# Moving the inverse root's refinement and the norm's shift from VectorE to GpSimd in the last stage

### Which function is being tuned?

```python
def _layernorm(x, axis=-1, eps=1e-05):
    m = jnp.mean(x, axis=axis, keepdims=True)
    v = jnp.var(x, axis=axis, keepdims=True)
    return (x - m) / jnp.sqrt(v + eps)

x = _layernorm(x + _L0_attn_ref(x, ...))
x = _layernorm(x + _L0_ffn_ref(x, ...))     # gate, up, silu, down on quantised x and h
```

### What does the change do?

The four instructions of the Newton step and the shift go from DVE to POOL, directly behind POOL's power, in the same step as the variance. On DVE the shift was one instruction with two operations; on POOL it is two instructions, so a group counts six links and not five. The waits for the earlier uses of scale and shift go with them, and the variance on DVE now waits for the group before to be finished.

```diff
@@ -107,7 +107,7 @@
 
 LAST_BANKS, LAST_FROM = 5, 2
 VAR_STEPS = 6
-LN_STEPS = 5
+LN_STEPS = 6
 
 
 class Turn:
@@ -1096,6 +1096,7 @@
                     return
                 e, cols = group
                 at = lambda k: e.quad(VAR_STEPS, k)
+                wait_after(dve, ln_step, e.quad(LN_STEPS))
                 g_bn, g_var, g_sums, g_d = bn[:, cols], var[:, cols], sums[:, cols], ln_d[:, cols]
                 if cols.start == 0:
                     dve.wait_ge(y_step, e.times(1, 1))
@@ -1111,29 +1112,6 @@
                 dve.wait_ge(var_step, at(5))
                 nc.vector.scalar_tensor_tensor(out=g_var, in0=g_d, scalar=0.25, in1=g_var,
                                                op0=ALU.mult, op1=ALU.add).then_inc(var_step, 1)
-
-            def inverse_std(n, alone):
-
-                group = norm_group(n, alone)
-                if not group:
-                    return
-                e, cols = group
-                sd, t, r = std[:, cols], ln_t[:, cols], rstd[:, cols]
-                def link(k, ins):
-                    ins.then_inc(ln_step, 1)
-                    dve.wait_ge(ln_step, e.quad(LN_STEPS, k))
-                dve.wait_ge(root_done, e.quad(1, 1))
-
-                if cols.start == 0:
-                    wait_after(dve, x1_done, e.times(1, -3))
-                if cols.stop == 8:
-                    wait_after(dve, o_done, e.back(8).times(1, -3))
-                link(1, nc.vector.tensor_tensor(t, sd, sd, ALU.mult))
-                link(2, nc.vector.tensor_tensor(t, t, var[:, cols], ALU.mult))
-                link(3, nc.vector.tensor_scalar(t, t, -0.5, 1.5, ALU.mult, ALU.add))
-                link(4, nc.vector.tensor_tensor(r, sd, t, ALU.mult))
-                nc.vector.scalar_tensor_tensor(out=shift[:, cols], in0=sums[:, cols], scalar=-0.5, in1=r,
-                                               op0=ALU.mult, op1=ALU.mult).then_inc(ln_step, 1)
 
             def residual1(n):
                 dve.wait_ge(proj_psum, n.times(1, 1))
@@ -1253,15 +1231,13 @@
             for n in range(4):
                 residual1(At(0, n))
             variance(At(0, 3), False)
-            inverse_std(At(0, 3), False)
             residual1(At(0, 4))
             invert_sums(At(0, G - 3))
             quantise_xh(At(0, 0))
             residual1(At(0, 5))
             quantise_xh(At(0, 1))
             run_straight(TILES, [
-                (2, residual1, 6), (3, lambda n: inverse_std(n, False), 4), (11, lambda n: inverse_std(n, True)),
-                (6, quantise_xh, 2), (8, quantise_last_h), (10, residual2),
+                (2, residual1, 6), (6, quantise_xh, 2), (8, quantise_last_h), (10, residual2),
                 (2, lambda n: variance(n, False), 4), (10, lambda n: variance(n, True)), (7, silu_up), (8, late_sums)])
 
 
@@ -1395,9 +1371,25 @@
             def inverse_root(n, alone):
                 if group := norm_group(n, alone):
                     e, cols = group
+                    sd, t, r, s = std[:, cols], ln_t[:, cols], rstd[:, cols], shift[:, cols]
+                    def link(k, ins):
+                        ins.then_inc(ln_step, 1)
+                        pool.wait_ge(ln_step, e.quad(LN_STEPS, k))
                     pool.wait_ge(var_step, e.quad(VAR_STEPS, VAR_STEPS))
                     wait_after(pool, ln_step, e.quad(LN_STEPS))
-                    nc.gpsimd.tensor_tensor(std[:, cols], var[:, cols], power[:, cols], ALU.pow).then_inc(root_done, 1)
+                    nc.gpsimd.tensor_tensor(sd, var[:, cols], power[:, cols], ALU.pow).then_inc(root_done, 1)
+                    pool.wait_ge(root_done, e.quad(1, 1))
+
+                    if cols.start == 0:
+                        wait_after(pool, x1_done, e.times(1, -3))
+                    if cols.stop == 8:
+                        wait_after(pool, o_done, e.back(8).times(1, -3))
+                    link(1, nc.gpsimd.tensor_tensor(t, sd, sd, ALU.mult))
+                    link(2, nc.gpsimd.tensor_tensor(t, t, var[:, cols], ALU.mult))
+                    link(3, nc.gpsimd.tensor_scalar(t, t, -0.5, 1.5, ALU.mult, ALU.add))
+                    link(4, nc.gpsimd.tensor_tensor(r, sd, t, ALU.mult))
+                    link(5, nc.gpsimd.tensor_tensor(s, sums[:, cols], r, ALU.mult))
+                    nc.gpsimd.tensor_scalar(s, s, -0.5, None, ALU.mult).then_inc(ln_step, 1)
 
             run_straight(TILES, [(6, round_x), (2, lambda n: inverse_root(n, False)), (10, lambda n: inverse_root(n, True)),
                                  (8, round_h), (8, late_job)])
```

### What does the profiler show before the change?

One profiled execution on the slowest core, in us unless ns is written; L12 is line 12 of the kernel. 1 busy time (PEld: TensorE's weight loads), 2 busy tenths in 40 slices (PEclk: granted clock), 3 DMA queues, 4 the chain that ended last, 5 costly groups with the idle time before them and its releaser, 6 DMA issues.

```text
span 3506.3 us, 69112 instructions
## 1 busy us (share of the span) xinstructions
PE 3377.0 (96%) x27752; PEld 1518.8 (43%) x27752; DVE 3217.4 (92%) x3531; ACT 2665.2 (76%) x4946; POOL 761.1 (22%) x871
## 2 busy tenths in 40 slices
PE   7959999999999999999999999999999999999997
PEld 4523333333333333333333333333333346676665
DVE  5758999999999999999999999999999949988887
ACT  5624888888888888888888888888888874444444
POOL 5730110101011001101010110011000016655554
PEclk9977999999999999999999999999999999999999
DMA  5431222222221222212122221122111112211110
GB/s 151 169 122 43 103 92 80 80 103 98 82 79 60 83 80 100 82 43 77 64 83 82 86 82 60 61 82 77 61 65 68 45 44 61 83 47 40 38 35 22
DMA packets 132972, 264.18 MB, mean 75 GB/s; under 512 B 30022, under 2 KB 84518, under 8 KB 114214
## 3 DMA queue, kind: packets, MB, share of 16 engines
q1 hardware_dynamic: 123436, 251.38, 20.6%
q10 hardware_dynamic: 9216, 8.39, 0.7%
HBM read 173.11 MB, written 84.93 MB: 74 GB/s over the span
## 4 chain that ended last, share of the span: by engine, by line
PE 88%; ACT 5%; issue 3%; DVE 3%; DMA 1%; POOL 1%; SPq 0%; ACTq 0%; POOLq 0%; DVEq 0%
PE ps L686 36%; PE ps L739 32%; PE ps L822 8%; PE ps L834 4%; PE ps L659 3%; ACT arena L933 2%; PE ps L749 1%; PE ps L726 1%; PE ps L666 1%; ACT arena L908 1%; DVE arena L1074 1%; ACT v_all L981 1%; DMA arena<-in_xT 1%; ACT arena L971 0%; DVE arena L1134 0%
## 5 line engine op out<-in xcount | busy, mean ns | idle before, releaser
L1074 DVE TENSOR_REDUCE arena<-ps 128x1 f32<-128x1024 f32 x2048 | 2495.3, 1222 | 57.2 <-PE ps L686 40.9
L933 ACT ACTIVATE arena<-ps 128x512 f32<-128x512 f32 x4096 | 2222.1, 597 | 317.6 <-PE ps L726 232.5
L686 PE MATMUL ps<-kst,qst 48*128 48x512 f32 x4096 | 1517.0, 451 | 14.4 <-DVE arena L1074 14.3
L726 PE MATMUL ps<-qst,kst 51*128 51x512 f32 x4096 | 1496.0, 447 | 0.2
L739 PE MATMUL ps<-arena 128*32 128x256 f32 x16384 | 1308.2, 392 | 16.8 <-ACT arena L908 15.9
L686 PEld LDWEIGHTS ps<-kst,qst 48*128 48x128 f32 x4096 | 613.0, 187 | 870.3 <-DVE arena L1074 703.5
L739 PEld LDWEIGHTS ps<-arena 128*32 128x32 f32 x16384 | 326.1, 108 | 738.8 <-issue 406.8
L726 PEld LDWEIGHTS ps<-qst,kst 51*128 51x128 f32 x4096 | 607.6, 185 | 15.6 <-ACT arena L933 12.2
L1351 POOL TENSOR_TENSOR arena<-arena,ones 128x16 bf16<-128x16 f32 x64 | 14.2, 222 | 2302.2 <-DVE arena L1079 2302.2
L822 PE MATMUL ps<-wgT,arena 128*128 128x352 f32 x512 | 195.3, 463 | 15.5 <-ACT arena L923 15.5
L834 PE MATMUL ps<-wdT,arena 128*128 128x256 f32 (+1 forms) x768 | 181.1, 385 | 17.7 <-ACT arena L971 16.5
(11 more groups left out here) (104 smaller groups left out, 2086.4 us busy)
## 6 DMA issues: line engine op xcount, KB each, us to landing
qk_parts<-arena SPq DMA_DIRECT2D x32, 1024.0 KB, 6.4
kst<-qk_parts SPq DMA_DIRECT2D x128, 256.0 KB
qst<-qk_parts SPq DMA_DIRECT2D x128, 256.0 KB
qk_whole<-arena SPq DMA_DIRECT2D x16, 1024.0 KB, 5.9
arena<-qk_whole SPq DMA_DIRECT2D x16, 1024.0 KB, 5.1
kst<-qk_parts SPq DMA_DIRECT2D x128, 128.0 KB
qst<-qk_parts SPq DMA_DIRECT2D x128, 128.0 KB
att<-arena SPq DMA_DIRECT2D x256, 34.0 KB
```

Source lines behind the costliest of these rows:

```text
L686: mm = nc.tensor.matmul(ps[:, i % S_BANKS, :], q[SROW:SROW + STACK, qt * P:(qt + 1) * P], k[SROW:SROW + STACK, kc * CHUNK:(kc + 1) * CHUNK ...
L726: nc.tensor.matmul(ps[:, bank_of_t(g.c, i), :], kst[g.u % 2][first:first + ROWS, kb * P:(kb + 1) * P], qst[g.u % 2][first:first + ROWS, qb ...
L933: nc.scalar.activation(pt[kb % 2][:, qb * CHUNK:(qb + 1) * CHUNK], ps[:, bank_of_t(g.c, i), :], ACT.Exp).then_inc(p_ready, 1)
L1074: nc.vector.tensor_reduce(mx[g.u % 2][:, i // 2, i % 2:i % 2 + 1], ps[:, bank:bank + 2, :].rearrange("p b t -> p (b t)"), AX.X, ALU.max).t ...
```

### What were the times without the change?

| what | value |
|---|---|
| time, median of 3 runs | 3508.35 us (3505.88 to 3509.93) |
| profiled execution: time / span | 3508.1 us / 3506.3 us |
| TensorE busy | 3377.0 us (96%) |
| VectorE busy | 3217.4 us (92%) |
| ScalarE busy | 2665.2 us (76%) |
| GpSimd busy | 761.1 us (22%) |
| chain that ended last | TensorE 88%, ScalarE 5%, issue 3%, VectorE 3%, GpSimd 1% |

### What happened to the run time?

Change in run time: -0.27%.

| what | before | after |
|---|---|---|
| time, median of 8 runs | 3509.52 us (3503.67 to 3515.47) | 3499.89 us (3494.86 to 3504.45) |
| ratio after to before | | 0.9973 (0.9962 to 0.9984) |
| profiled execution: span | 3506.3 us | 3502.2 us |
| last stage in it, from TensorE's first down matmul to the end | 3506.3 - 2885.5 = 620.8 us | 3502.2 - 2890.6 = 611.6 us |

The kernel became 9.6 us, 0.27%, faster. The two spans differ by less, because the attention, which the change doesn't touch, took 5.1 us longer in the recorded execution of after; the last stage alone shows 9.2 us. In what follows the last stage is therefore read from the traces, and by its period: the four tiles that share one inverse root.

What follows compares the result with a forecast made beforehand. TensorE was taken to pace the last stage, waiting once in four tiles for ScalarE's copy, late through norm1. Sum: 3508.3 - 12 + 0.8, about 3497 us; predicted 3497.5, between 3492 and 3508.

Steps and rivals of the forecast that it cites:

- The bound: Last stage: TensorE sets the pace at 9.56 us a tile; its wait for ScalarE's late copy costs about 1.0 us a group.
- two parts of the late start: Between power and norm1, 2.9 us: DVE first did a residual, then ran five links stretched to as much as 0.85 us.
- Norm1's start: After GpSimd's power: six links 0.30 us apart take 1.8 us, so norm1 starts about 1.0 us earlier.
- The gain of a group: Last stage, four tiles: the copy nearly in time, 0.85 us a group for about 14 groups, 12 us.
- the way to slower: GpSimd's later rounding stretches DVE's maxima and scales, delaying down matmuls; 1 us a group beyond the gain, 3522 us; slower: 0.10.
- The end: From the last power to norm2: six GpSimd links take 1.8 us where five DVE links took 1.0, so 0.8 us lost.

### Why was the prediction right, and where its sum was off?

The prediction was 3497.5 us, 10.9 us less than the 3508.35 us then known of the kernel before; measured were 3499.9 us, 9.6 us less than the 3509.5 us measured beside it.

**The bound was right.** It said that TensorE paces the last stage and loses about 1.0 us once in four tiles: ScalarE sits before norm1 until scale and shift are there, and so copies the turned tile late, for which TensorE's gate and up matmuls wait. After the change this wait is gone in the middle of the stage (5.6 us in 300 before, none after). With norm1 put back to its old place by four idle links on GpSimd, DVE still relieved, the wait came back (5.4 us in the same 300) and the kernel took 3520.6 us. With 1.5 us of idle work a group given back to DVE and norm1 left early, it took 3501.5 us. So the time hangs on norm1's start and not on DVE's load.

**The main cause.** The prediction named two parts of the late start: DVE first did a residual, and then its links were stretched beside GpSimd's work. The second is what the change won. In the kernel before, GpSimd began to round h the moment its power ended, and three of DVE's five small instructions lasted 0.41, 0.65 and 0.85 us, each until 0.03 us after a GpSimd instruction had ended, where they take 0.17 alone. With GpSimd merely made to wait until DVE had finished, nothing moved, the five took 0.15 to 0.17 us each and the kernel 3498.0 us (ratio 0.9958, 0.9946 to 0.9971), at least as fast as the change within the noise. The residual was still ahead of the links there, and the step that bears the group's wait was in most groups only about 0.1 us longer than an undisturbed one. With the refinement put ahead of the residual instead, its first link only lasted longer, 0.88 us, and the kernel took 3511.8 us (ratio 1.0005). The change won because on GpSimd the refinement comes ahead of the rounding, where on DVE it ran against it. The Trainium skill, "SBUF — State Buffer", section "Who interferes with whom", says that VectorE and GpSimd share a port pair under an exclusive lock, taken by whichever is issued first for its whole instruction, and that a VectorE instruction with two SBUF inputs contends with a GpSimd instruction that reads SBUF; it counts `tensor_scalar`, which has one, among those that can contend in a two-port mode. The trace agrees: the held-up instructions, two `tensor_tensor` and a `tensor_scalar`, end 0.03 us behind GpSimd's, and those that start 0.02 to 0.03 us ahead of GpSimd's next (0.17 us) are not held up. Which mode the `tensor_scalar` ran in, no trace here shows.

**Norm1's start was sized well.** Links on GpSimd were taken at 0.30 us each from small instructions in the attention; they start 0.28 us apart. Norm1 was to start 1.0 us earlier; in the group shown it starts 1.08 us earlier.

**The gain of a group was sized too large.** The term that was off is "I count 0.85 us a group": it measured 39.27 - 38.55 = 0.72 us in the group shown and 0.68 on average over 14 groups. Gate and up won their whole wait back, but the down matmuls later in the same step gave some of it up again, 0.56 us of waiting and not 0.26. That is the way to slower that the prediction named, in small. The rounding of h now runs beside DVE's scales, one of which lasted 0.78 us and not 0.19, until GpSimd's instruction ended. So ScalarE's rounding of h, counted from the step's start, came only 0.41 us earlier where norm1 came 1.08 earlier, and the silu behind it came too late for TensorE's down matmuls. No run takes this hold-up away alone, but the trace of after sizes it: in a group with norm1 at its usual place, where the scale lasted 0.94 us, the step was longer too, 10.02 us and not 9.87. The loss is 0.3 us in most groups, not the 1 us beyond the gain for which the price was 3522 us.

**The end was right.** It was to lose 0.8 us; from the power's end to norm2 it is 1.75 us and not 1.03, a loss of 0.72. Added up from the traces: the 14 groups gained 9.5 us (12 were forecast), the group ahead of them, which the sum left out, 0.5, and the stretch behind the last down matmuls lost 0.8: 9.2 us, beside 9.6 us between the medians.

### What carries over to other kernels?

Before you move work between VectorE and GpSimd because one of them is busier, look at how long the same small instruction takes with the other engine idle and with it running, and at whose end it ends: here three instructions that cost 0.17 us alone cost up to 0.85 us, and a wait that kept GpSimd still for 1.5 us won as much as moving the work. A link on the slower engine (0.28 us against 0.20) was still the better one, since it came in that engine's own order ahead of what had held it up. What the engine does next then starts later, and meets the next instruction on the other side; count that too: here it took back 0.3 us of 1.0.

### What was not expected of the hardware?

A wait added to an engine made the kernel faster by 13.3 us (3497.96 beside 3511.27): GpSimd's 1.5 us of standing still were off TensorE's path, and its rounding was on DVE's.

The hold-up works both ways. In the changed kernel with four links more on GpSimd, three of its small links lasted 0.93, 0.48 and 0.87 us and not 0.20 to 0.24, beside DVE instructions of 0.53 to 0.89 us over 704 columns, near the end of the kernel; each ended 0.05 to 0.09 us behind the DVE instruction.

There TensorE waited 2.2 us for one copy, and then, back at work, fell to a granted clock of 0.50, its 1.2 GHz level, at which it ran for the 3.4 us from 3493.4 to 3496.8 before 1.00 came back. A wait of 1.75 us in the kernel before, at 3440.96, left the clock at 1.00. The fall was seen once, in the one execution recorded of that kernel.
